# First-half loops of a fused adaLN block in another order on all engines

**Profiler page.** One profiled execution on the slowest core, in us unless ns is written; L12 is line 12 of the kernel. 1 busy time (PEld: TensorE's weight loads), 2 busy tenths in 40 slices (PEclk: granted clock), 3 DMA queues, 4 the chain that ended last, 5 costly groups with the idle time before them and its releaser, 6 DMA issues.

```text
span 2767.5 us, 61567 instructions
## 1 busy us (share of the span) xinstructions
PE 2633.1 (95%) x21416; PEld 2152.8 (78%) x21416; DVE 2308.6 (83%) x5242; ACT 1513.2 (55%) x3109; POOL 1455.6 (53%) x1406
## 2 busy tenths in 40 slices
PE   7799999999999999999888899999999999999997
PEld 4588887888788878777676688888878778788876
DVE  5788888888888898988898888888888888888875
ACT  3454455445544554444335766767766666666661
POOL 2343344344433444444466766665666666776653
PEclk8999999999999999999999999999999999999999
DMA  3100000010000010000111100000110100101001
GB/s 101 28 9 9 17 2 16 9 38 2 1 1 13 11 39 9 17 17 24 45 48 45 32 10 17 14 17 14 32 29 24 36 16 29 32 29 32 17 26 43
DMA packets 77731, 65.63 MB, mean 24 GB/s; under 512 B 15394, under 2 KB 72698, under 8 KB 77434
## 3 DMA queue, kind: packets, MB, share of 16 engines
q1 hardware_dynamic: 77434, 61.70, 7.5%
HBM read 49.10 MB, written 12.58 MB: 22 GB/s over the span
## 4 chain that ended last, share of the span: by engine, by line
PE 72%; DVE 11%; issue 7%; POOL 6%; ACT 2%; DMA 1%; SPq 0%; DVEq 0%; ACTq 0%; POOLq 0%
PE PS L273 64%; PE PS L813 3%; DVE Z L1532 2%; DVE U L1678 2%; POOL ZC L2356 1%; PE PS L766 1%; PE PS L775 1%; POOL RL L2316 1%; POOL X0L L2320 1%; PE PS L486 1%; PE PS L424 1%; PE PS L843 1%; DVE X L1532 1%; DVE PX L1532 1%; DVE PS L1915 1%
## 5 line engine op out<-in xcount | busy, mean ns | idle before, releaser
L1335 ACT ACTIVATE PR<-PS,SM 128x256 f32<-128x256 f32 (+1 forms) x512 | 279.2, 554 | 103.4 <-DVE SM L1920 101.8
L1133 ACT ACTIVATE FB<-PS,BC 128x512 f32<-128x512 f32 x192 | 132.1, 688 | 347.2 <-PE PS L273 344.0
L1678 DVE TENSOR_TENSOR U<-PS,CST 128x512 f32<-128x512 f32 x384 | 236.7, 677 | 33.5 <-PE PS L273 33.4
L1915 DVE CUSTOM_DVE_ANT_0 PS<-PS,MSK 128x256 f32<-128x256 f32 (+1 forms) x512 | 202.6, 436 | 48.8 <-PE PS L273 47.5
L2316 POOL TENSOR_TENSOR RL<-FB,RH 128x512 fp32r<-128x512 f32 x96 | 131.6, 1371 | 204.3 <-DVE RH L1656 204.3
L2328 POOL TENSOR_TENSOR SBD<-SBD,TMP 128x256 f32<-128x256 f32 x84 | 65.2, 776 | 317.6 <-DVE TMP L1670 317.6
L273 PE MATMUL PS<-W2H,RH 128*128 128x256 f32 x768 | 227.6, 296 | 0.3 <-DVE RL L1659 0.3
L2451 POOL TENSOR_TENSOR SM<-SM,COL 128x8 f32<-128x8 f32 x128 | 215.2, 1682 | 10.6
L273 PE MATMUL PS<-W2H,RL 128*128 128x256 f32 x768 | 215.8, 281 | 0.0
L273 PE MATMUL PS<-W2L,RH 128*128 128x256 f32 x768 | 215.7, 281 | 0.0
L273 PE MATMUL PS<-X1H,W1H 128*128 128x512 f32 x384 | 159.3, 415 | 8.5 <-ACT FB L1133 6.6
(11 more groups left out here) (264 smaller groups left out, 8914.1 us busy)
## 6 DMA issues: line engine op xcount, KB each, us to landing
PX<-in_L_attn_x SPq DMA_DIRECT2D x16, 512.0 KB, 4.0
TB<-in_k_rot SPq DMA_DIRECT2D x64, 128.0 KB, 2.1
SG<-in_L_attn_W SPq DMA_DIRECT2D x24, 256.0 KB, 2.8
xp_scratch<-PX SPq DMA_DIRECT2D x8, 512.0 KB, 3.0
xs_scratch<-X SPq DMA_DIRECT2D x64, 64.0 KB, 1.5
ZS<-xs_scratch SPq DMA_DIRECT2D x16, 256.0 KB, 2.9
GG<-xp_scratch SPq DMA_DIRECT2D x7, 512.0 KB, 3.7
out<-GG SPq DMA_DIRECT2D x7, 512.0 KB, 4.2
```

What stands on the lines that cost most here:

```text
L1133: e.activation(FB[:, hb % 2, :], PS[:, 5, :], ACT.Relu, bias=BC[:, l % 2, 4 + hb:5 + hb]).then_inc(*a_re.up(n, hb))
L1335: t = e.activation(PR[:, par, 256 * i + lo:256 * i + hi], PS[:, 3 + par, 256 * i + lo:256 * i + hi], ACT.Exp, bias=S[:, 40 + 2 * g + i:41 ...
L1678: e.tensor_tensor(heads(U[:, u % 6, :], 4), heads(PS[:, g, :], 4), bcast(CM, 4), ALU.mult).then_inc(*d_mk.up(n, u))
L1915: t = e.tensor_tensor_reduce(o, o, MSK[:, z:z + hi - lo], 1.0, NEG, ALU.add, ALU.max, S[:, 32 + 2 * g + i:33 + 2 * g + i])
```

**Old kernel.**

| | before |
|---|---|
| median of 3 runs | 2773.57 us (2766.88 to 2775.44) |
| profiled execution | 2769.28 us, span 2767.5 us, mean granted clock 0.985 |
| PE busy | 2633.1 us, 95% of the span |
| DVE busy | 2308.6 us, 83% |
| ACT busy | 1513.2 us, 55% |
| POOL busy | 1455.6 us, 53% |

**Reference program.**

```python
# first half: 3 layers, x is 2 x 2048 x 256, 16 heads of 16
q = x @ Wq + bq; k = x @ Wk + bk; v = x @ Wv + bv
Qf, Kf = favor(q, omega), favor(k, omega)      # exp(u - h), exp(-u - h)
S = S + k_i v_i^T; z = z + k_i                 # along the sequence
a = (q_i S) / (q_i z + 1e-6)
h = layer_norm(x + a @ Wo + bo, ln1)
x = layer_norm(h + relu(h @ W1 + bf1) @ W2 + bf2, ln2)
# around it
h = layernorm(x) * (1 + ca) + sa
x = x + ga * linear_attention_layers(h)
h = layernorm(x) * (1 + cb) + sb
x = x + gb * window_attention_layers(h)
```

**Modification.** The calls inside one step of the first half stand in another order on TensorE, ScalarE, VectorE and GpSimd. On TensorE the first value product comes ahead of the first down product, and up and down products of the feed-forward part change places. On VectorE the application of the second norm moves from the end of a step to the start of the next, the values' bias and the running key sums move across the same border, and masks, states and rounded rows of the feed-forward part are mixed differently. On GpSimd the residual bias of a tile moves from the step before into its own, and the feed-forward bias of tile n - 2 replaces that of tile n - 1. The instructions themselves, their shapes and their number stay. Waits for freed weight buffers move from the second half's loop into the helper that splits weights, and the wait for the end of the first half moves on ScalarE from tile 8's end to the first gelu call.

```diff
@@ -660,14 +660,14 @@
             w, m = n - 1, n - 2
             up(m, 1)
             proj(n, 0)
-            up(m, 2)
             proj(n, 1)
             proj(n, 2)
             proj(n, 3)
+            values(n, 0)
             down(m, 0)
-            values(n, 0)
+            up(m, 2)
+            down(m, 1)
             values(n, 1)
-            down(m, 1)
             favor(n, 0, 2)
             favor(n, 1, 3)
             favor(n, 2, 0)
@@ -678,24 +678,24 @@
             turn_k(n, 0)
             turn_k(n, 1)
             up(m, 4)
+            scores(n, 0)
             key_sums(n)
-            scores(n, 0)
             down(m, 2)
             up(m, 5)
             sums(n, 0)
             scores(n, 1)
+            up(m, 6)
             down(m, 3)
-            up(m, 6)
             sums(n, 1)
             scores(n, 2)
+            down(m, 4)
             up(m, 7)
-            down(m, 4)
             sums(n, 2)
             scores(n, 3)
             down(m, 5)
             turn_h(w)
+            down(m, 6)
             if n < 23: turn_x(n + 1)
-            down(m, 6)
             if n < 23: up(w, 0)
             sums(n, 3)
             if n < 23: spread(n)
@@ -1235,26 +1235,26 @@
             operands(n, 2)
             operands(n, 3)
             attention(w, 0)
+            attention(w, 1)
+            relu(m, 2)
             features(n, 0, 2)
-            relu(m, 2)
-            attention(w, 1)
             features(n, 1, 3)
             features(n, 2, 0)
+            features(n, 3, 1)
             relu(m, 3)
-            features(n, 3, 1)
             keep_rows(n, 0)
             keep_rows(n, 1)
             relu(m, 4)
             relu(m, 5)
             numerators(n, 0)
             relu(m, 6)
+            numerators(n, 1)
             relu(m, 7)
-            numerators(n, 1)
             high_mid(w, 0)
             high_mid(w, 1)
-            numerators(n, 2)
             if n < 23: high_row(n + 1, 0)
             if n < 23: high_row(n + 1, 1)
+            numerators(n, 2)
 
         def high_x(u):
             if not 0 <= u < NU:
@@ -1384,6 +1384,9 @@
                 return
             L = q // 8
             e.wait_ge(*f_ga[hb].at(q))
+            if q == 0 and hb == 0:
+                e.wait_ge(*t_bf.at(7))
+                first_half_over(e)
             if 0 < q < NQ - 1:
                 if hb % 2:
                     e.wait_ge(*g_rl[hb].at(q - 1))
@@ -1450,8 +1453,6 @@
         high_o(0)
         for u in range(1, NU):
             i, q = u % 4, u // 4 - 2
-            if u == 4:
-                e.wait_ge(*t_bf.at(7))
             exps(u, 1)
             exps(u, 0)
             high_x(u + 3)
@@ -1477,8 +1478,6 @@
             copy_sums(u)
             keep_k(u + 2)
             keep_q(u + 2)
-            if u == 8:
-                first_half_over(e)
             high_o(u)
             if i == 3:
                 high_h(q + 1)
@@ -1537,10 +1536,15 @@
             H, L = turned_x(slot)
             e.tensor_tensor(L[:, k, :], PS[:, bank, :], H[:, k, :].bitcast(F), ALU.subtract).then_inc(*lo.up(n, k))
 
+        FREED = {12: f_pk.at(31), 13: f_pq.at(31), 14: f_pv.at(31), 15: f_wo.at(31), 16: f_wo.at(31), 17: f_ga[5].at(7), 18: f_ga[5].at(7),
+                 19: f_up[4].at(7), 20: f_up[4].at(7), 21: f_dn[5].at(7), 22: f_dn[5].at(7), 23: f_dn[5].at(7)}
+
         def split(p):
             e.wait_ge(*s_w[p % 2].at(p))
             if p == P2 + 3:
                 e.wait_ge(*e_up.at(23, 7))
+            if p - P2 in FREED:
+                e.wait_ge(*FREED[p - P2])
             for h, _, s in split_parts(p):
                 t = e.tensor_copy(h, s)
             t.then_inc(*d_wh.up(p))
@@ -1812,59 +1816,55 @@
         rounded(0, 1)
         splits(2, "a")
         add_bv(2, 0)
-        add_bv(2, 1)
-        splits(2, "v")
-        running(2, 0)
-        running(2, 1)
         for n in range(2, 24):
             w, m, z = n - 1, n - 2, n - 3
+            splits(n, "v")
+            if z >= 0: norm2_b(z)
+            add_bv(n, 1)
+            rounded(m, 2)
+            running(n, 0)
+            running(n, 1)
             carry(n)
-            rounded(m, 2)
-            rounded(m, 3)
             add_wo(w)
             norm1_s(w)
+            masks(n, 0)
             normaliser(n)
-            masks(n, 0)
+            rounded(m, 3)
             norm1_c(w)
+            state(n, 0)
             rounded(m, 4)
-            state(n, 0)
             masks(n, 1)
+            splits(n, "m0")
             rounded(m, 5)
+            state(n, 1)
             rounded(m, 6)
-            state(n, 1)
+            masks(n, 2)
             norm1_b(w)
-            masks(n, 2)
-            if n < 6: prologue(n + 2)
-            splits(n, "m0")
-            splits(n, "m1")
-            if z in CH3: norm3_s(z)
+            rounded(m, 7)
             state(n, 2)
             masks(n, 3)
+            splits(n, "m1")
             lower(w, 0, 0, 1, a_h, d_h)
             lower(w, 1, 1, 1, a_h, d_h)
             if n < 23: lower(n + 1, 0, 2, 0, a_x, d_x)
             if n < 23: lower(n + 1, 1, 3, 0, a_x, d_x)
-            rounded(m, 7)
-            splits(n, "m2")
-            if n < 6: modulate_a(n + 2)
+            if z in CH3: norm3_s(z)
             state(n, 3)
             if n < 23: scale_num(n, 0)
             if n < 23: scale_num(n, 1)
+            if n < 23: rounded(w, 0)
+            if n < 23 and m >= 0: add_down(m)
             if z in CH3: norm3_c(z)
-            if n < 23 and m >= 0: add_down(m)
-            if n < 23: rounded(w, 0)
+            splits(n, "m2")
+            if n < 6: prologue(n + 2)
+            if n < 23 and m >= 0: norm2_s(m)
+            if z in CH3: norm3_b(z)
+            if n < 6: modulate_a(n + 2)
+            if n < 6: modulate_b(n + 2)
             if n < 23: rounded(w, 1)
-            if z in CH3: norm3_b(z)
             if n < 23: splits(n + 1, "a")
-            if n < 6: modulate_b(n + 2)
-            if n < 23 and m >= 0: norm2_s(m)
+            if n < 23: add_bv(n + 1, 0)
             if n < 23 and m >= 0: norm2_c(m)
-            if n < 23 and m >= 0: norm2_b(m)
-            if n < 23: add_bv(n + 1, 0)
-            if n < 23: add_bv(n + 1, 1)
-            if n < 23: splits(n + 1, "v")
-            if n < 23: running(n + 1, 0)
-            if n < 23: running(n + 1, 1)
 
         def low_x(u):
             if not 0 <= u < NU:
@@ -2124,7 +2124,6 @@
             if u == 30:
-                e.wait_ge(*f_pq.at(31))
                 split(P2 + 13)
...
@@ -2387,39 +2380,38 @@
         rsqrt(("p", 3))
         key_state(1, 2)
         key_state(1, 3)
-        add_bf2(0)
         low_hidden(0, 0)
+        features_of(1 if 2 == 2 else 2)
         splits(2, "a")
-        add_bo(2)
         for n in range(2, 24):
             w, m, z = n - 1, n - 2, n - 3
             low_attention(w, 0)
             low_attention(w, 1)
-            low_hidden(m, 2)
             scale_queries(n, 0)
             scale_queries(n, 1)
+            low_hidden(m, 2)
+            add_bo(n)
+            key_state(n, 0)
+            low_hidden(m, 4)
+            rsqrt(("1", w))
+            low_hidden(m, 6)
+            key_state(n, 1)
+            key_state(n, 2)
+            splits(n, "m1")
+            splits(n, "v")
             if n < 23 and n + 1 == 19: gate_rows(0)
-            rsqrt(("1", w))
-            low_hidden(m, 4)
-            key_state(n, 0)
-            key_state(n, 1)
+            add_bf2(m)
+            if n < 23: low_hidden(w, 0)
+            if z in CH3: rsqrt(("3", z))
+            if n < 23 and m in CH3: add_bias(m)
+            if n < 23 and n + 1 == 19: gate_rows(1)
+            if n < 23 and n + 1 in (2, 11): features_of(1 if n + 1 == 2 else 2)
+            splits(n, "m2")
+            if n < 23: splits(n + 1, "a")
+            key_state(n, 3)
             if n < 6: rsqrt(("p", n + 2))
-            if n < 23 and n + 1 == 19: gate_rows(1)
-            low_hidden(m, 6)
-            splits(n, "v")
-            splits(n, "m1")
-            key_state(n, 2)
-            if z in CH3: rsqrt(("3", z))
-            splits(n, "m2")
-            key_state(n, 3)
-            if n < 23: add_bf2(w)
-            if n < 23: low_hidden(w, 0)
-            if n < 23: splits(n + 1, "a")
-            if n in (2, 11): features_of(1 if n == 2 else 2)
-            if n < 23 and m in CH3: add_bias(m)
+            splits(n, "m0")
             if n < 23 and m >= 0: rsqrt(("2", m))
-            splits(n, "m0")
-            if n < 23: add_bo(n + 1)
 
         def table(u):
             if 0 <= u < NU:
...
```

More of the change, by code:

```diff
@@ L2141, in _ @@
             if u == 30:
-                e.wait_ge(*f_pv.at(31))
                 split(P2 + 14)
             if u == 32:
-                e.wait_ge(*f_wo.at(31))
                 split(P2 + 15)
@@ L2213, in _ @@
             if u == 29:
-                e.wait_ge(*f_pk.at(31))
                 split(P2 + 12)
             if u == 37:
-                e.wait_ge(*f_ga[5].at(7))
                 split(P2 + 17)
```

(2 more changed lines are left out.)

**Outcome.** Run time went down by 1.6%.

The kernel takes 2724.27 us (median of four runs, 2722.86 to 2726.52) against 2773.23 us before (also a median of four runs), a ratio of 0.9836 with a 95% interval of 0.9821 to 0.9851: 1.6% faster. The forecast was 2758 us with a range from 2733 us; the direction was right and the gain was about three times the 16 us of the sum.

What follows compares the result with a forecast made beforehand. The prediction took TensorE to bound the first half, so that only its standstill could be won back. Its terms, 14 + 5 - 3 = 16 us, gave 2758 us, with a range of 2733 to 2782 us.

Steps and rivals of the forecast that it cites:

- the 16 us of the sum: Whole kernel: 14 us from ordinary steps plus 5 us from longer steps minus 3 us for new waits.
- TensorE bounds the first half and the second half is untouched: First half: TensorE busy 245.68 of 250 us, so only its standstill can be won back; second half's lists stay.
- A little under half of 1.5 us a step comes back, 14 us in all: First half's 22 loop steps: weight load's waits for masks and GpSimd's products, at most some 33 us, give back 14 us.
- About 5 us come back in the last steps: Steps also making second norm and second half's opening norm: half the values' bias moves ahead of second norm, about 5 us.
- New waits give back 3 us: Where an up product now stands behind a down product and a rounded row comes later: some 3 us lost.
- VectorE at 87% may deliver late: Rounded rows or values reach TensorE late, 0.7 us more in each of 22 steps, about 2789 us; slower 0.18.

**Why the prediction was wrong.**

**The main cause of the gain.** In the old order VectorE's norms (the last four instructions of a layer norm on each tile) ran beside GpSimd's additions and subtractions in SBUF. Four instructions that take 1.67 us by themselves took up to 5.55 us, and what TensorE needed next (score masks, values' bias) stood behind them on VectorE's list. With GpSimd merely made to wait until each norm was over, every list as before, the kernel was 30 us faster (ratio 0.9893 against 0.9836 for the change), about two thirds of the gain. The order itself also makes the kernel less sensitive: with the norms stretched again in the new order, by multiplications on GpSimd that nothing uses, the kernel still kept a ratio of 0.9903, though with only a little over half of VectorE's old extra load. The two parts overlap, for each of these two kernels has some 60% of the gain. That VectorE's new list, which puts masks and half of the values' bias ahead of the norms, brings the rest was not tested by itself. The new order on TensorE and ScalarE alone made the kernel 0.55% slower, and on VectorE and GpSimd alone 0.6% faster.

**TensorE bounds the first half and the second half is untouched: right.** After the change TensorE is busy 649.00 of 649 us in steps 7 to 19, and only 2.9 us of the 46 us between the profiled spans lie behind step 23.

**A little under half of 1.5 us a step comes back, 14 us in all: too small, and right in size partly by luck.** The bound of 1.5 us a step was the sum of the weight load's waits for masks and for GpSimd's products. The twelve ordinary steps from 7 to 19 gained 17.9 us, 1.5 us each, and there was no reason in the profile to halve the bound. But the two waits did not count alike. With GpSimd kept off the norms, the waits for masks were gone and those for GpSimd's products were as long as before (12.0 us from 150 to 1340 us), and yet 15.1 of the 17.9 us came back. So the masks' wait, about half of the bound, stood for more than its length and the other for little. Nor was the bound of a kind that cannot be passed: in this stretch before, TensorE showed 659.37 of 667 us busy, so 7.6 us idle, and 17.9 us came back. Ends of matmuls are modelled in the profile, so that a part of each stop shows as busy time. The Trainium skill, "Trainium Kernel Development and Optimization", section "Performance Expectations", calls matmul busy time a bad metric for how close a kernel is to roofline, because matmuls are pipelined. The trace agrees in that 7.6 us of idle time stood against 17.9 us won back.

**About 5 us come back in the last steps: the step that failed most.** They gave 25.4 us. The prediction looked at one long interval of 62.0 us and at a window that ended at 1250 us, counted 5 us of idle time in it, and took that for the whole. Three of the last four steps took 61.3 to 61.5 us, and the first of them 57.2 us. TensorE stopped for the values' bias in each of the four, for 14.8 us, and the window held one of the four stops. It was idle for 16.1 us there in all, and the time that TensorE then worked at a lower granted clock (0.97 on average against 1.00 after, an estimate of 5 to 6 us) was put at nothing. The prediction also read the values' bias behind the second norm as a matter of order alone. The norm's own length was in the trace: four instructions in 5.55 us where four of the same form took 1.67 us just before (from 1254.66 us).

**New waits give back 3 us: did not happen.** TensorE shows no idle time in the kernel after from step 2 to step 23.

**VectorE at 87% may deliver late: did not happen.** VectorE's load was taken as fixed, since no instruction was removed. It fell by 129.5 us, and by 68.6 us (to 2240.0 us) where nothing was changed but that GpSimd waited for the norms: the load depended on what GpSimd did at the same time. In steps 7 to 19 VectorE was busy 562.89 of 667 us before and 489.65 of 649 us after, and the margin that the forecast feared for grew. With only TensorE's and ScalarE's calls in the new order the kernel took 2781.84 us, near the 2789 us that the prediction named for late deliveries. But there TensorE waited for the sum that the first norm starts from, 0.5 us in 18 steps, and not for the rounded rows or the values that the prediction named.

**What stays open.** The low parts of the hidden rows also got shorter, from 1013 to 698 ns, and making GpSimd wait for the norms does not touch them (1033 ns). How much of the last third of the gain is theirs, how much is the order's, and how much was only the price of making GpSimd wait (TensorE then waited 5.8 us for GpSimd's late subtractions) was not measured apart.

**What to carry to other kernels.**

When a profile shows one form of instruction at two lengths on VectorE, look at what GpSimd does at that moment before taking the busy share as given: in this kernel the load of VectorE was a matter of the schedule. A wait on the engine that has slack, so that it stays clear of a long SBUF-only group on the loaded one, is a small edit to try before a new order of all lists; here three such waits brought about two thirds of what the new order brought. And sum a stretch by the distance between one instruction's repeats over all steps, not by a window and not by the idle time of a pipelined engine.

**What the runs showed of the hardware.**

VectorE's instructions with both tensors in SBUF and GpSimd's with tensors in SBUF come close to taking turns. In an ordinary step of the kernel before, VectorE's four and GpSimd's two ran at the same time (VectorE, then GpSimd):

```profile
909.43 3.57 DVE L1532 SCALAR_TENSOR_TENSOR X<-Z,ST,BB 128x256 f32<-128x256 f32 x4
```

```profile
909.01 2.92 POOL L2311 TENSOR_TENSOR X<-X,BB 128x512 f32<-128x512 f32 x2
```

Alone they take 1.67 and 2.54 us, 4.2 us together; side by side they took from 909.01 to 913.00 us, 4.0 us. The turns are not complete: in the last steps, VectorE's four beside four of GpSimd took 6.0 us (1255.99 to 1261.97 us), where the lengths alone add up to some 6.8 us. The Trainium skill, "SBUF — State Buffer", section "Who interferes with whom", states that a VectorE instruction with two SBUF inputs contends with a GpSimd instruction that reads SBUF. In its section "Summary: rules for kernel authors" the one issued second blocks until the first is done. The trace agrees in the 4.0 us, and in that groups with one input in PSUM kept their time (U 676 and 683 ns). It does not agree for short GpSimd operands: four powers of 128x4, which also read SBUF, kept GpSimd busy for 4.33 us across a norm, and the norms stayed at 477 to 481 ns. So in these runs it was not GpSimd's being busy that stretched a norm; the instructions that did had tensors of 128x256 to 128x1024.

Behind each of the three stops of 4.3 us in the last steps of the kernel before, TensorE's granted clock fell to the lower of its two levels (0.50 from 1200 to 1204 us, after idle time from about 1196 us) and then came back to 1.00 (from 1206 us).
